# Causal attention with key-major probabilities and score products over all 128 rows with zero-padded keys

## The diff under test

Part A is rewritten; parts B and C stay. The scores are made twice. First query by key, as before, but for the maximum alone: the product now goes over all 128 rows, with the stacked queries of four heads as they are and with keys that are zero but for one head's 32 rows (`kG`). Then the negated maxima are turned by a product with the identity and added into the spare row of a third stacking of the queries (`q2`), against a row of ones in the keys, and a second score product gives key by query, already less the maximum (`scores_by_key`). Its exponential is the operand of the value product directly. So the transposes of the probabilities, their copies out of PSUM and GpSimd's division fall away. The values get a column of ones, which gives the sums; each group of four heads is turned to read the sums, their reciprocals are spread and turned back, and VectorE multiplies. The units of all sequences follow each other without a break, written out and not looped, with the second product 24 units behind the first.

```diff
-    sel = np.zeros((P, 4, 4, P), f)
+    sel = np.zeros((P, 4, 5, P), f)
     for g in range(4):
         for hh in range(4):
-            for e in range(4):
-                for d in range(A_HDIM):
-                    src, dst = A_HDIM * (4 * g + hh) + d, 32 * hh + A_HDIM * e + d
-                    sel[src, g, 0 + e % 2, dst] = 1.0
-                    sel[src, g, 2 + e // 2, dst] = 1.0
+            for d in range(A_HDIM):
+                src, dst = A_HDIM * (4 * g + hh) + d, 32 * hh + d
+                for slot, shifts in enumerate(((8, 16), (24,), (8, 24), (16,), (0,))):
+                    for shift in shifts:
+                        sel[src, g, slot, dst + shift] = 1.0
     out["a_sel"] = sel
+    out["a_one"] = (np.arange(P) % 32 == 0).astype(f).reshape(P, 1)
...
+    m = np.concatenate([np.where(bad, MASKED, 0.0), np.where(first, MASKED, 0.0), causal, causal.T, np.eye(P)], 1)
...
+UNITS = A_HEADS * TILES
+GROUPS = A_HEADS // 4
+NU = BATCH * UNITS
+NG = BATCH * GROUPS
+PER = 4 * TILES
+LAG = PER + 8
+A_SLOTS = range(-66, NU + 60)
...
+H_AT, Q_AT, QR_AT, K_AT, KR_AT, V_AT = -53, -49, -47, -45, -43, -35
+STACKQ_AT, STACKK_AT, STACK2_AT, TURN_AT, BACK_AT = -11, -9, 18, 46, 52
+Q_HOMES, K_HOMES = 2, 3
+Y_AT, YT_AT, H2_AT = 103, 108, 118
...
+BY_VECTOR = ("q", "qr", "k", "kr", "turn", "back", "yt")
+GEN = {fill: i for i, fill in enumerate(gen_order())}
+GEN_ACT = {fill: i for i, fill in enumerate(f for f in gen_order() if f[0] not in BY_VECTOR)}
+GEN_DVE = {fill: i for i, fill in enumerate(f for f in gen_order() if f[0] in BY_VECTOR)}
+GEN_LIST = gen_order()
...
-        qk_hi = sb("qk_hi", [P, 2, TOKENS], f32r)
-        qk_lo = sb("qk_lo", [P, 2, TOKENS], f32r)
-        qkG = sb("qkG", [P, 2, 4, TOKENS], f32r)
+        qk_hi = sb("qk_hi", [P, 2, 2, TOKENS], f32r)
+        qk_lo = sb("qk_lo", [P, 2, 2, TOKENS], f32r)
+        qG = sb("qG", [P, Q_HOMES, TOKENS], f32r)
+        kG = sb("kG", [P, K_HOMES, 4, TOKENS], f32r)
+        q2 = sb("q2", [P, 2, TOKENS], f32r)
+        negmax = sb("negmax", [P, 2, TILES, P])
         wo_rows = sb("wo_rows", [P, 4, P])
-        values = sb("values", [P, TILES, A_HEADS, 32])
-        negmax = sb("negmax", [P, A_HEADS * TILES])
-        den = sb("den", [P, 2, 4])
-        rden = sb("rden", [P, 2, 4])
-        prob = sb("prob", [P, RING, 4, TOKENS])
-        probT = sb("probT", [P, 2, 4, TOKENS])
-        oT = sb("oT", [P, 4, TOKENS])
+        values = sb("values", [P, 2, TILES, A_HEADS, 32])
+        probT = sb("probT", [P, 3, 4, TOKENS])
+        oT = sb("oT", [P, 2, TOKENS])
+        rden = sb("rden", [P, 2, TILES, 4])
+        rden_w = sb("rden_w", [P, 2, TILES, 4, 32])
+        oN = sb("oN", [P, GROUPS, TOKENS])
...
-        sc = [ps(f"sc{i}", [P, TOKENS]) for i in range(3)]
-        pt = [ps(f"pt{i}", [P, TOKENS]) for i in range(2)]
+        tm = [ps(f"tm{i}", [P, TOKENS]) for i in range(3)]
+        km = [ps(f"km{i}", [P, TOKENS]) for i in range(2)]
         po = ps("po", [P, TOKENS])
...
-                def scores(i):
-                    h, j = units[i]
-                    g, hh = divmod(h, 4)
-                    if j == 0 and hh == 0:
-                        pe.wait_ge(g_act, A_ACT.at(b, "g7") if g == 3 else A_ACT.start(b))
-                    if i >= 3:
-                        pe.wait_ge(e_d, b * NU + i - 2)
-                    r = slice(32 * hh, 32 * hh + 32)
-                    bank, width = sc[i % 3], (j + 1) * P
-                    nc.tensor.matmul(bank[:, 0:width], qkG[r, 0, g, j * P:(j + 1) * P],
-                                     qkG[r, 1, g, 0:width], start=True, stop=False)
-                    nc.tensor.matmul(bank[:, j * P:width], ident_bf, causal_mask,
-                                     start=False, stop=True).then_inc(s_full, 1)
-                def turn(i):
-                    h, j = units[i]
-                    if i % 4 == 0:
-                        pe.wait_ge(scaled, b * NQ + i // 4 + 1)
-                    if i >= 2:
-                        pe.wait_ge(t_act if by_act[i] else t_dve, b * (NU // 2) + i // 2)
-                    for k in range(j + 1):
-                        last = nc.tensor.transpose(pt[i % 2][:, k * P:(k + 1) * P],
-                                                   prob[:, i // 4 % RING, i % 4, k * P:(k + 1) * P], ident[:, :])
-                    last.then_inc(t_full, 1)
-                def weigh(u):
-                    g, j = divmod(u, 4)
-                    pe.wait_ge(t_act, b * (NU // 2) + 2 * u + 2)
-                    pe.wait_ge(t_dve, b * (NU // 2) + 2 * u + 2)
-                    if u == 0:
-                        pe.wait_ge(*gfree(b, "v"))
-                    if j == 0 and g:
-                        pe.wait_ge(o_act, b * 4 + g)
-                    pe.sem_inc(pe_passed, 1)
-                    for k in range(j + 1):
-                        for hh in range(4):
-                            last = nc.tensor.matmul(po[32 * hh:32 * hh + 32, j * P:(j + 1) * P],
-                                                    values[:, k, 4 * g + hh, :],
-                                                    probT[:, u % 2, hh, k * P:(k + 1) * P],
-                                                    start=(k == 0), stop=(k == j))
-                    last.then_inc(o_full, 1)
...
+            def begin(name, k):
+                i = GEN[name, k]
+                if i >= 2:
+                    user = GEN_LIST[i - 2]
+                    if user[0] in BY_VECTOR:
+                        pe.wait_ge(g_dve, GEN_DVE[user] + 1)
+                    else:
+                        pe.wait_ge(g_act, GEN_ACT[user] + 1)
+                return gen[i % 2]
...
+            def stack(bank, gr, c, stop):
+                b, g = divmod(gr, GROUPS)
+                nc.tensor.matmul(bank[:, :], sel[:, 5 * g + 2 * c, :], qk_hi[:, b % 2, c, :], start=True, stop=False)
+                return nc.tensor.matmul(bank[:, :], sel[:, 5 * g + 2 * c + 1, :], qk_lo[:, b % 2, c, :], start=False, stop=stop)
+            def stack_rows(name, gr, c):
+                bank = begin(name, gr)
+                if c == 0:
+                    pe.wait_ge(lo_d, 2 * (gr // GROUPS) + 1)
+                else:
+                    pe.wait_ge(lo_d, 2 * (gr // GROUPS) + 2)
+                stack(bank, gr, c, True).then_inc(g_fill, 1)
+            def stack_with_max(gr):
+                bank = begin("stack2", gr)
+                stack(bank, gr, 0, False)
+                pe.wait_ge(max_d, PER * (gr + 1))
+                for j in range(TILES):
+                    last = nc.tensor.matmul(bank[:, j * P:(j + 1) * P], negmax[:, gr % 2, j, :], ident[:, :],
+                                            start=False, stop=(j == TILES - 1))
+                last.then_inc(g_fill, 1)
+            def scores(u):
+                gr, i = divmod(u, PER)
+                j, hh = divmod(i, 4)
+                if i == 0:
+                    pe.wait_ge(g_act, GEN_ACT["stackk", gr] + 1)
+                need(pe, max_d, u - 2)
+                pe.sem_inc(pe_passed, 1)
+                bank, width = tm[u % 3], (j + 1) * P
+                nc.tensor.matmul(bank[:, 0:width], qG[:, gr % Q_HOMES, j * P:width], kG[:, gr % K_HOMES, hh, 0:width], start=True, stop=False)
+                nc.tensor.matmul(bank[:, j * P:width], ident_bf, causal_mask, start=False, stop=True).then_inc(tm_full, 1)
+            def scores_by_key(u):
+                gr, i = divmod(u, PER)
+                k, hh = divmod(i, 4)
+                if i == 0:
+                    pe.wait_ge(g_act, GEN_ACT["stack2", gr] + 1)
+                need(pe, exp_d, u - 1)
+                pe.sem_inc(pe_passed, 1)
+                bank, width = km[u % 2], TOKENS - k * P
+                nc.tensor.matmul(bank[:, 0:width], kG[:, gr % K_HOMES, hh, k * P:(k + 1) * P], q2[:, gr % 2, k * P:TOKENS],
+                                 start=True, stop=False)
+                nc.tensor.matmul(bank[:, 0:P], ident_bf, causal_keys, start=False, stop=True).then_inc(km_full, 1)
+            def weigh(gr, k):
+                b, g = divmod(gr, GROUPS)
+                pe.wait_ge(exp_d, PER * gr + 4 * k + 4)
+                if k == 0:
+                    need(pe, o_out, gr)
+                if k == 0 and g == 0:
+                    pe.wait_ge(g_act, GEN_ACT["v", b] + 1)
+                pe.sem_inc(pe_passed, 1)
+                width = TOKENS - k * P
+                for hh in range(4):
+                    last = nc.tensor.matmul(po[32 * hh:32 * hh + 32, k * P:TOKENS], values[:, b % 2, k, 4 * g + hh, :],
+                                            probT[:, (4 * gr + k) % 3, hh, 0:width], start=(k == 0), stop=True,
+                                            skip_group_check=True)
+                last.then_inc(w_done, 1)
...
+                gr = group_at(s, TURN_AT)
+                if gr is not None:
+                    bank = begin("turn", gr)
+                    pe.wait_ge(o_out, gr + 1)
```

(206 more changed lines are left out.)

352 lines of the change are left out of this document (113 added, 239 removed).

## What the kernel has to compute

```python
# x: (8, 512, 128); the kernel's first half is this attention, 16 heads of 8, causal
h = layernorm(x) * (1 + ca) + sa
q, k, v = rope(h @ Wq.T), rope(h @ Wk.T), h @ Wv.T
scores = einsum('bhqd,bhkd->bhqk', q, k) / sqrt(8)
probs = softmax(scores + triu_mask, axis=-1)
x = x + ga * (einsum('bhqk,bhkd->bhqd', probs, v) @ Wo.T)
# the second half: 6 layers of local attention (window 32, 16 heads of 64) and a gated FFN
h = layernorm(x) * (1 + cb) + sb
x = x + gb * ffn_stack(h)
```

## The kernel as it stood

| | before |
|---|---|
| median of 3 runs | 4407.87 us (4395.4 to 4430.56) |
| profiled execution, own time / span | 4409.03 us / 4407.3 us |
| granted TensorE clock, mean | 0.906 |
| first and last score product of part A (L405) | 42.7 us, 955.0 us |
| TensorE busy | 3998.6 us (91%) |
| VectorE busy | 3520.4 us (80%) |
| ScalarE busy | 2544.9 us (58%) |
| GpSimd busy | 2552.0 us (58%) |

### Profiler output for the unedited kernel

The page is one execution under the profiler, slowest core; times in us unless marked ns, Lnnn a source line. Parts: engine busy times, 40 slices in busy tenths (PEclk is TensorE's granted clock), DMA queues, the critical chain, the costliest instruction groups (busy, mean ns, idle before and its releaser), DMA issues. The chain is left out here.

```text
span 4407.3 us, 153325 instructions
## 1 busy us (share of the span) xinstructions
PE 3998.6 (91%) x66018; PEld 2914.3 (66%) x66018; DVE 3520.4 (80%) x5436; ACT 2544.9 (58%) x4654; POOL 2552.0 (58%) x1429
## 2 busy tenths in 40 slices
PE   7899999986998999999999999999999999999996
PEld 4555555545776777777776777777776777777774
DVE  5655555536888889999988898999988889998993
ACT  4544555534555666656656566666665566666563
POOL 2333333326666676667666666667766666666662
PEclk7866666658999999999999999999999999999997
DMA  1000000001211122221211122122121111212112
GB/s 46 4 3 2 2 2 2 3 26 41 54 49 48 48 54 55 53 56 48 62 54 47 49 54 54 52 56 56 48 54 52 51 54 49 56 50 53 50 48 61
DMA packets 122834, 188.19 MB, mean 43 GB/s; under 512 B 24910, under 2 KB 44134, under 8 KB 121964
## 3 DMA queue, kind: packets, MB, share of 16 engines
q1 hardware_dynamic: 122220, 179.07, 15.0%
HBM read 23.78 MB, written 4.19 MB: 6 GB/s over the span
## 5 line engine op out<-in xcount | busy, mean ns | idle before, releaser
L1251 POOL TENSOR_TENSOR rc<-rc,rnorm 128x1024 f32<-128x1024 f32 x384 | 734.5, 1933 | 358.5 <-DVE rnorm L205 358.5
L1245 POOL TENSOR_TENSOR rc<-rc,rs 128x1024 f32<-128x1024 f32 x384 | 905.2, 2369 | 34.5 <-DVE rs L1313 30.8
L1273 POOL TENSOR_TENSOR prob_b<-prob_b,rinv 128x1024 f32<-128x1024 f32 x192 | 365.9, 1906 | 653.0 <-DVE rinv L1386 653.0
L562 POOL TENSOR_TENSOR prob<-prob,rden 128x512 f32<-128x512 f32 (+3 forms) x128 | 297.6, 2325 | 661.3 <-DVE rden L674 661.3
L1307 DVE TENSOR_TENSOR rc<-proj,rope_b 128x1024 f32<-128x1024 f32 x384 | 469.2, 1222 | 114.9 <-PE proj L853 63.8
L941 PE MATMUL ring<-pT,vmoved 64*64 64x32 f32 x18432 | 436.0, 221 | 115.1 <-issue 113.8
L1093 ACT ACTIVATE oT_b<-ring 128x512 f32<-128x512 f32 x384 | 209.6, 596 | 564.6 <-PE ring L941 564.6
L941 PEld LDWEIGHTS ring<-pT,vmoved 64*64 64x64 f32 x18432 | 401.0, 135 | 179.5 <-issue 162.3
L890 PEld LDWEIGHTS ring<-ident,rc 128*128 128x128 f32 x3072 | 362.3, 143 | 235.5 <-POOL rc L1251 77.2
L890 PE MATMUL ring<-ident,rc 128*128 128x128 f32 x3072 | 455.9, 278 | 62.2 <-POOL rc L1251 59.4
L1321 DVE TENSOR_REDUCE sums<-squares 128x16 f32<-128x1024 f32 x384 | 460.2, 1198 | 44.5 <-ACT squares L1105 42.3
(11 more groups left out here) (163 smaller groups left out, 8837.0 us busy)
## 6 DMA issues: line engine op xcount, KB each, us to landing
vmoved<-vown SPq DMA_DIRECT2D x576, 128.0 KB, 2.4
vmoved<-vown SPq DMA_DIRECT2D x192, 192.0 KB, 2.5
vmoved<-vown SPq DMA_DIRECT2D x576, 64.0 KB, 2.1
wqkv_raw<-in_L_ffn_Wqkv SPq DMA_DIRECT2D x40, 192.0 KB, 2.7
wo<-in_L_ffn_Wo SPq DMA_DIRECT2D x6, 512.0 KB, 4.2
x_attended<-xtok SPq DMA_DIRECT2D x8, 256.0 KB, 2.0
xtok_c<-x_attended SPq DMA_DIRECT2D x8, 256.0 KB, 4.4
out<-xtok_c SPq DMA_DIRECT2D x8, 256.0 KB, 2.5
```

The source lines that it names most:

```text
L1245: nc.gpsimd.tensor_tensor(rc[:, k % 2, c, :], rc[:, k % 2, c, :], rs[:, c, :], ALU.add).then_inc(add_done, 1)
L1251: nc.gpsimd.tensor_tensor(dst, dst, rnorm[:, k % 2, c * HEADS:(c + 1) * HEADS].rearrange("p (h o) -> p h o", o=1).broadcast_to([P, HEADS, ...
L1273: nc.gpsimd.tensor_tensor(pr, pr, rinv[:, :, :].rearrange("p q (s o) -> p q s o", o=1).broadcast_to([P, PAIRS, 2, KEYS]), ALU.mult).then_i ...
```

## Forecast, written ahead of the run

TensorE at a low granted clock bounds the causal half; with work about even, 1.79 us a unit scales to 1.18 at full clock, taken as 1.4 with waits and a clock near 0.9, saving 200 us: 4205 us, range 4080 to 4400.

## Measured

Faster: a run takes 5.0% less time than it did.

The kernel after takes 4187.34 us in the median of 4 runs (4180.53 to 4200.05), beside 4402.75 us for the kernel before: a ratio of 0.9499, 95% interval 0.9466 to 0.9532. A repetition of the kernel after gave 4181.4 us. The profiled execution has a span of 4178.8 us, against 4407.3 us before.

What follows compares the result with a forecast made beforehand.

Steps and rivals of the forecast that it cites:

- Low clock as a result of thin work and not of idle time alone: Causal half: TensorE busy 183.60 of 200 us at clock 0.66; 32-row scores, short transposes and 32-column outputs hold it low.
- the narrow rows: Causal half: score products using 32 of the 128 rows, named among the thin work behind the 0.66 clock.
- Work at equal clock about even: TensorE, causal half: second product pair gains only 0.1 us a unit, other additions give back about 0.14 us.
- the new second pair of products: Causal half, each unit: added score by key with its mask, 0.43 us at full clock for 384 columns.
- the transposes taken away: Causal half: probability transposes, 245.5 us of TensorE in 700 us, priced at four a unit, 0.54 us at full clock.
- A gain from batches no longer draining: Causal half: the gain must come from the clock and from batches no longer draining; no separate size given.
- ScalarE no limit: Causal half: ScalarE, busy 102.79 of 200 us before, loses work and should not limit.
- The size: Causal half: 512 units from about 917 us to 717 us, 1.4 us each, so 200 us less; kernel 4205 us.
- The clock of 0.9: Causal half: mean granted clock assumed near 0.9 after the change, against 0.66 before.
- The way to the other side: Causal half: clock stays near 0.6, added work on top, 1.95 us a unit, kernel about 4490 us; slower given 0.14.

## Review

### Why the prediction was right in sum, and where it missed

**The main cause.** The causal half was bound by TensorE at a low granted clock, and the change raised that clock from 0.66 to 0.90 while TensorE's work stayed the same (busy time times clock: 551 us before, 544 us after). The 512 units went from 912 to 681 us, and the kernel from 4403 to 4187 us, a ratio of 0.950 (0.947 to 0.953). What raised the clock is that every score product goes over all 128 rows. In the kernel before, that edit alone, with the transposes and the loop left as they were (its scores then mix four heads, so its values are not the reference's), gave 4236 against 4424 us and a clock of 0.87. In the kernel after, with the two score products put back on 32 rows and the rest of the new structure in place, it took 4679 us at a clock of 0.58 with the same values computed, slower than the kernel it replaced by 255 us. The new structure without the wide products is a loss. With them it is worth some 27 to 49 us more: 4236 and 4187 us, or 188 and 215 us less than the kernel before beside them. Against the old structure with wide products, TensorE has 42 us more work at full clock (502 to 544) and idles 91 us less (168 to 77).

**Low clock as a result of thin work and not of idle time alone: right, and the reason is finer than was said.** The prediction read it from a stretch in which TensorE was busy all of 4.00 us at 0.50, and from the clock's rise behind two projections over all rows, which these traces bear out (0.52 from 540 to 544 us, 1.00 from 544 to 548). With 32-row products in the new kernel TensorE was busy for 1136.71 of 1155 us and got 0.58. In the kernel before, the clock could fall with no idle time before it and stay down while TensorE was busy (length, TensorE busy, clock, DMA share, GB/s):

```profile
570.00:574.00 4.00, 4.00 (x42) 1.00 0.00 0
575.00:612.00 37.00, 36.47 (x221) 0.50 0.00 0
```

Between the first and the last score product it fell 22 times and stayed at half for 10 to 61 us each time, 621 us in all. With the wide score products put into it, it fell 23 times, but was at half for 198 us; in the kernel after it fell 29 times, each time behind 1.6 to 2.7 us of idle time in 4 us, and was back within 3 to 7 us, 137 us in all. So wide products did not make the falls fewer: they made the recovery quick, and the falls that were left had idle time before them.

The Trainium skill, page "TensorE: Matmul & The Clock Gate", section "What's actually happening", says that a hardware monitor sets the clock by how busy TensorE has recently been. This case's traces agree for idleness (behind a wait of 2.25 us the clock was at 0.56 over 4 us) but show that the profile's busy share is not the measure: 98% busy went with 0.58.

The prediction named the narrow rows as the cause. Two things were found at work. Rows by themselves: without any mask product, score products on 32 rows had the same work at full clock as on 128 (442 and 452 us) but a clock of 0.65 against 0.88, and took 4329 against 4121 us. And the meeting of products on part of the rows with products on all of them: with the scores on all rows and only the short mask products on 32 (three quarters of the mask left out), the clock fell to 0.70 and the time rose to 4526 us. An added product over all rows and 512 columns per unit, beside 32-row scores, did not lift the clock at all (0.59, 4868 us). How the two combine is open; no run separates the wait for a weight load from the switch itself.

**Work at equal clock about even: right in sum, but by terms that cancel, which was luck.** The prediction priced the new second pair of products, a score of 384 columns and its mask, at 0.43 us at full clock, as the 32-row pair of before runs. On all rows the pair takes 0.30 us. Had the pairs cost what was forecast, the work would not have been even: with 32 rows in both score products of the new kernel it was 659 us, 108 more than before, and on all rows 544, some 115 us less for the 1024 pairs. On the other side of the sum the transposes taken away were priced too high, at four for each unit and 0.54 us; the trace has 1280 for 512 units, 2.5 each, about 0.34 us. The dear pair of before has its weight load exposed: between a 32-row product and a 128-row product the next weights were not loaded ahead, so the load of a 32-row score began only with its own product (both at 122.77 us in the kernel before). On equal rows it began with the mask before it, at half clock 0.09 us ahead of its product. The Trainium skill, page "TensorE: Matmul & The Clock Gate", section "Step-by-step: what each phase is for", says that weight loads are pulled ahead of products under way when the row groups do not conflict or a background buffer takes them; the trace agrees for scores and masks on equal rows, and shows no such pull where 32 or 64 rows meet 128.

**A gain from batches no longer draining, and ScalarE no limit: wrong as said.** TensorE idled for 78 us between the first and last score before and for 77 us after. The pauses at the ends of the sequences went (3.4 us of the 8 from 514 to 522 us, for one), but new ones came: once for each group of four heads ScalarE writes the padded keys in four pieces, 2.76 us, the exponentials wait behind it, and TensorE behind these, 74.1 us in all. ScalarE did lose work on the mean (471.78 us busy between first and last score, then 362.61), but it is what TensorE waits for. Every fall of the clock in the new kernel came behind 1.6 to 2.7 us of idle time, and the 137 us at half clock are the difference between 1.00 and 0.90. The new structure does save idle time against the old one with wide products, 168 us to 77; that was no term of the prediction. Nor did the ends get shorter: the way to the first score product grew by 4 us and the way from the last one to the second half by 11.

**The size: right.** 1.4 us a unit and a clock near 0.9 were forecast; it was 1.33 us and 0.90. The clock of 0.9 was taken and not worked out, so that the two met is in part luck. The way to the other side, a clock that stays near 0.6, was priced at 1.95 us a unit and 4490 us, which is 1.17 us of work at full clock; with that clock made by 32-row products, the new kernel had 659 us of it for 512 units, 1.29 each, and took 4679 us.

### What to carry to other kernels

Before counting TensorE's work, look at the granted clock of the stretch: where TensorE was 100% busy at 0.50 in this kernel, the shape of the products, and not their number, was the thing to change. A product on 32 rows streams the same columns on 128 rows with zeros around one operand: without masks the work at full clock was 442 and 452 us, and the wide one was 208 us faster. The zeros are not free, since ScalarE spends 2.76 us on each group of four heads to place the keys among them. Keep the products of one stream on the same rows, short mask products included, and when a change takes work away, check what engine the new evictions land on and who queues behind them.

### What the runs showed of the hardware that was not expected

- Rows changed how long the clock stayed at half much more than how often it fell. In the kernel before it fell 22 times and was at half for 621 us on 32 rows, and 23 times and 198 us on 128. In the kernel after it fell 19 times, for 20 to 157 us each, on 32 rows, and 29 times, for 3 to 7 us each, on 128.
- 64 rows are hardly better than 32: 4624 us at 0.62 and 4679 us at 0.58, against 4181 us at 0.92 on 128.
- 128 columns of bf16 mask on 32 rows, beside long products on all rows, cost some 345 us: 4526 against 4181 us.
- Beside scores on 32 rows, 512 added columns over all rows for each unit raised the time by 188 us (4679 to 4868) and the clock from 0.58 to 0.59 only.
